# Merging the first two blocks of an eight-core convolution, attention and filter kernel

## The chip, the cores and the metric

The kernel runs as one program on the 8 cores of one Trainium2 chip. Each core computes half of one of four images (the even or the odd tokens of its output), so pairs of cores share an image's first part. The metric is device microseconds (us) of the slowest core for one launch. Engines are written PE (TensorE), DVE (VectorE), ACT (ScalarE), POOL (GpSimd) and SP (SyncE); PEld is the weight load of PE.

## The reference

Three layers on x of 4 x 128 channels x 64 x 64 in float32. The change touches only how the first one starts:

```python
red = einsum('bchw,oc->bohw', x, w_reduce) + b_reduce      # x is the group-normed input, 32 groups
ker = einsum('bohw,ko->bkhw', red, w_span) + b_span        # 7x7 taps for 8 groups, at each pixel
out = einsum('bgckhw,bgkhw->bgchw', patches, ker)          # dilated by 2, padded by 6
x = x + out                                                # layer 0, an involution
t = t + attention(layernorm(t))                            # windows of 64 tokens, 4 heads
t = t + filters(layernorm(t))                              # long filters and 3 taps, 4 experts
weights = y_hard - y_soft + y_soft                         # the gates: softmax of 4 logits and its argmax
```

## The kernel before

The program consists of blocks. In a block each engine has its own list of instructions and meets the others only at semaphores, and at the end of a block all engines meet. The first block (lines 267 to 424) loads and prepares. The second (from line 513) makes the group norm's factors and the whole involution. The later blocks hold the attention, the spectrum and the filters.

First block. SP issues all loads in one list (L271 to L285): the reduce weights and bias, the span weights three times over (L274), the span bias (L275), x in four parts (L277), the gates' four small inputs (L278 to L282), then the attention's weights (L283 to L285). POOL writes constants, the frames of the strips and zeroes of the tap table (L335, 98 x 6414). DVE (L392 to L424) scales the reduce weights by their rows' norms (L394 to L402), scales the transposed span weights (L407, L409), counts the statistics of x part by part (bn_stats, L389, two of them for each part), and has the gates' first four operations (L419 to L422) between the second and third part. ACT does the exponential, a copy of the attention's transposed weights and two roots.

Second block, start. SP loads the expert matrices m_raw (L520), of which two fit. DVE aggregates the statistics (L815, L817), PE averages over groups (L592, L594), ACT takes the root (L720), DVE ends the chain with the factors (L827, L829). Then DVE scales the span table and writes it in two halves of half precision (L833 to L846) and copies it to 16 places of the tap table (L853). Meanwhile POOL and ACT write the normed strip of the first unit (L543, L724) and POOL goes on to the second strip and to `angles` (L563 to L574), the arguments of cosines that are needed later.

The involution has four units, each a quarter of the pixels. For each unit PE makes `reduce` (L608), ACT and DVE take it out (L737, L893; DVE makes the low part), PE makes `kernels` for 8 channel groups (L625) into two halves of psW, DVE (and for unit 0 ACT too) takes them out (L904, L731), and then in 8 rows PE transposes `windows` (L641) and multiplies (`involve`, L659), which DVE adds to X (L915). All kernels of unit 0 come ahead of its rows; those of later units lie between the rows of the unit before. The order is written out by hand: `reduce` of the next unit stands behind row 1, its kernels in rows 3 to 7. Between DVE's take-outs of the kernels of unit 0 stand the remaining gate operations (L861 to L879), `gate_made` at their end.

Beside this ACT weighs the loaded matrices by the gates (L756) at fixed rows, and POOL sums them (`expert_sum`, L553 to L559) in the order j, sign. There are two strip buffers, so strip 2 can only be written when the windows of unit 0 have all been read (a wait at L540); POOL's list has it behind the four sums of j = 0 and 1, at the start of unit 1's sums (L581), and strip 3 behind those of j = 2 and 3. Each strip after the first is three POOL instructions (224, 1920 and 224 columns); the first is two, of 224 and 960, with two more on ACT.

```python
for u in range(UNITS):
    if u and u + STRIPS - 1 < UNITS:
        strips(u + STRIPS - 1)
    for j in range(u * M_CHUNKS // UNITS, (u + 1) * M_CHUNKS // UNITS):
        expert_sum(j, 0)
        expert_sum(j, 1)
```

## Time and profile before

| what | us |
|---|---|
| median of 3 runs | 518.15 (516.83 to 518.55) |
| the profiled execution | 523.29 |
| its span, on core 1, the slowest | 521.7 |
| spans of the other cores | 506.7 to 514.4 |
| granted TensorE clock, core 1 and the others | 0.918; 0.933 to 0.940 |
| first `involve` of core 1 starts at | 55.98 |
| last block of layer 0 ends on core 1, about | 175.7 |

Times in the profile count from the first instruction of the core. The profiled execution took 1.6 us more than its longest span and 5.1 us more than the median. A timeline row gives start, duration, engine, line, operation, output and inputs, how many were merged, and in brackets the idle time of the engine just before and what ended it.

### The profile page before, as it was taken

Reading aid. Unit: us, or ns where it says so; the run is one execution under the profiler, and the core shown is the slowest. Engines: PE = TensorE matmul, PEld = TensorE weight load, DVE = VectorE, ACT = ScalarE, POOL = GpSimd, SP = SyncE. Lnnn points to the kernel's source line nnn. Section 1 sums busy time; section 2 is a strip of 40 time slices with the busy share of each in tenths; the row PEclk is TensorE's granted clock in tenths of the full one; section 3 lists DMA queues with packets and bytes.
Section 4 is the critical chain, followed back from the end, with each engine's and each line's share of the span. In section 5 each row is a group of like instructions: output and inputs, shape, how many; then the busy total and the mean of one; then the engine's idle time right before and its main releaser. Section 6 shows DMA issues by size and latency. Waiting matters only on the chain.

```text
span 521.7 us, 15556 instructions; the slowest of 8 cores (506.7 to 521.7 us)
## 1 busy us (share of the span) xinstructions
PE 422.4 (81%) x6127; PEld 323.6 (62%) x6127; DVE 345.6 (66%) x577; ACT 280.6 (54%) x438; POOL 147.0 (28%) x151
## 2 busy tenths in 40 slices
PE   0235886978785598898748998799999999999997
PEld 0124674757574255455535433388888888888876
DVE  4688384867578378748784884867777777777602
ACT  0343572848643356556445982656666666666512
POOL 7389058685420055111200794000000000000000
PEclk9995798999888599989987999689999999999999
DMA  5400042333200001959995455989979899980002
GB/s 146 111 22 1 3 131 77 111 98 89 80 3 2 22 1 32 285 175 271 279 168 121 163 198 155 154 160 170 175 167 171 166 165 171 181 178 10 1 0 82
DMA packets 50338, 61.25 MB, mean 117 GB/s; under 512 B 6650, under 2 KB 45148, under 8 KB 47964
## 3 DMA queue, kind: packets, MB, share of 16 engines
q1 hardware_dynamic: 50268, 60.27, 50.6%
q8 instruction: 50, 0.82, 0.7%
q14 instruction: 20, 0.16, 0.1%
HBM read 40.33 MB, written 19.92 MB: 115 GB/s over the span
## 4 chain that ended last, share of the span: by engine, by line
PE 47%; DVE 8%; issue 5%; ACT 4%; DMA 1%; SPq 1%; POOL 0%; DVEq 0%; ACTq 0%; POOLq 0%
PE psZT L1633 24%; PE psS L1615 5%; PE psZT L1615 3%; PE psZT L1654 2%; PE psS L1497 2%; PE psZT L1356 1%; PE psZT L1438 1%; DVE shared L2097 1%; DVE red L1873 1%; PE psS L1391 1%; PE psZT L1407 1%; PE psS L1555 1%; PE psZT L1373 1%; DVE red L1880 1%; DVE f_m L1947 1%
## 5 line engine op out<-in xcount | busy, mean ns | idle before, releaser
L1633 PE MATMUL psZT<-shared,M 128*128 128x256 f16 x1152 | 141.7, 274 | 0.6 <-DVE shared L2097 0.6
L1633 PEld LDWEIGHTS psZT<-shared,M 128*128 128x128 f16 x1152 | 112.8, 98 | 15.7 <-issue 1.3
L2097 DVE SCALAR_TENSOR_TENSOR shared<-psS,scales,shared 128x1024 f16<-128x1024 f32 x64 | 81.3, 1281 | 32.2 <-ACT shared L1837 32.2
L1837 ACT ACTIVATE shared<-psS,scales 128x1024 f16<-128x1024 f32 x64 | 70.8, 1115 | 47.9 <-PE psS L1615 34.4
L2097 DVE SCALAR_TENSOR_TENSOR shared<-psZT,scales,shared 128x1024 f16<-128x1024 f32 x32 | 41.0, 1282 | 15.4 <-ACT shared L1837 15.3
L744 ACT ACTIVATE win<-psX 100x512 f32<-100x512 f32 x64 | 35.0, 593 | 23.5 <-PE psX L641 23.5
L1837 ACT ACTIVATE shared<-psZT,scales 128x1024 f16<-128x1024 f32 x32 | 35.7, 1115 | 22.0 <-PE psZT L1615 16.2
L1322 POOL TENSOR_SCALAR_AFFINE_SELECT shared<-shared 64x1024 f32<-64x1024 f32 x16 | 18.8, 1177 | 86.6 <-ACT shared L1693 85.9
L641 PE MATMUL psX<-weights,strip 128*100 128x128 f32 x256 | 39.2, 300 | 4.8 <-issue 2.5
L1615 PE MATMUL psS<-filt_room,U 96*128 96x256 f16 x256 | 39.9, 280 | 2.7 <-DMA U<-ufreq 2.2
L904 DVE COPY wide<-psW 100x1024 f32<-100x1024 f32 (+1 forms) x32 | 33.9, 1087 | 8.8 <-PE psW L625 7.3
L641 PEld LDWEIGHTS psX<-weights,strip 128*100 128x100 f32 x256 | 30.8, 141 | 7.7 <-issue 6.2
L625 PE MATMUL psW<-red,taps 98*128 98x64 f16 x512 | 22.5, 205 | 13.7 <-DVE wide L904 7.0
L553 POOL TENSOR_TENSOR M<-M 128x512 f32<-128x512 f32 x16 | 23.0, 1437 | 37.9 <-ACT M L756 37.9
L659 PE MATMUL psM<-wide,win 100*32 100x32 f32 x2048 | 26.5, 203 | 7.0 <-issue 4.5
L659 PEld LDWEIGHTS psM<-wide,win 100*32 100x32 f32 x2048 | 22.4, 115 | 14.4 <-issue 14.3
L1615 PEld LDWEIGHTS psS<-filt_room,U 96*128 96x128 f16 x256 | 25.2, 99 | 8.5 <-issue 4.9
L625 PEld LDWEIGHTS psW<-red,taps 98*128 98x128 f16 x512 | 19.5, 105 | 15.7 <-issue 15.0
L1615 PE MATMUL psZT<-filt_room,U 96*128 96x256 f16 x128 | 20.1, 280 | 2.2 <-DVE shared L2097 2.2
L1391 PEld LDWEIGHTS psS<-shared 32*64 32x64 f32 x512 | 8.0, 140 | 19.2 <-issue 19.0
L608 PE MATMUL psW<-strip,wrT 128*96 128x256 f32 x32 | 12.1, 538 | 8.3 <-POOL strip L543 8.3
L915 DVE SCALAR_TENSOR_TENSOR X<-psM,span_m,X 128x256 f32<-128x256 f32 x32 | 15.4, 481 | 5.1 <-PE psM L659 3.3
(242 smaller groups left out, 734.8 us busy)
## 6 DMA issues: line engine op xcount, KB each, us to landing
filt<-filt_room SPq DMA_DIRECT2D x16, 768.0 KB, 8.5
filt_room<-filt SPq DMA_DIRECT2D x48, 256.0 KB, 5.8
raw<-m_raw SPq DMA_DIRECT2D x16, 512.0 KB, 4.2
filt_room<-filt SPq DMA_DIRECT2D x48, 128.0 KB, 5.1
ufreq<-shared SPq DMA_DIRECT2D x48, 128.0 KB, 2.1
U<-ufreq SPq DMA_DIRECT2D x48, 128.0 KB, 3.1
U<-ufreq SPq DMA_DIRECT2D x48, 64.0 KB, 3.5
X<-x SPq DMA_DIRECT2D x4, 512.0 KB, 7.7
```

The costliest lines, as they stand in the source:

```text
L553: nc.gpsimd.tensor_tensor(half_m[:, n % 2], part[:, 0:2], part[:, 2:4], ALU.add).then_inc(paired, 1)
L625: last = nc.tensor.matmul(psW[:, (cl + 1 + g) % 2, at * BLKS:(at + 1) * BLKS], taps_all[:, tap:tap + P], red[:, cl % 2, at * BLKS:(at + 1) ...
L641: last = nc.tensor.transpose(psX[0:WINP, nb * P:(nb + 1) * P], flat[:, nb, 40 * r:40 * r + WINP], ident[:])
L659: last = nc.tensor.matmul(bank[32 * ct:32 * ct + 32, :, r % 2 * 4:r % 2 * 4 + 4, nb * 4:nb * 4 + 4], win[:, r % 2, nb, 32 * ct:32 * ct + 3 ...
L744: nc.scalar.activation(win[:, r % 2, 4 * half:4 * half + 4].rearrange("p n c -> p (n c)"), psX[0:WINP, half * CH:(half + 1) * CH], ACT.Cop ...
L904: nc.vector.tensor_copy(band[:, cl % 2, :, g, 0:mine], src[:, :, 0:mine]).then_inc(w_out, 1)
L915: nc.vector.scalar_tensor_tensor(out=xv, in0=psM[:, q % 2, g * 256:(g + 1) * 256].rearrange("p (m x) -> p m x", m=8), scalar=span_m[:, 4 + ...
L1322: nc.gpsimd.affine_select(out=rows, in_=rows, compare_op=ALU.is_ge, fill=NEG, base=0, pattern=[[0, NPAIR * HEADS], [-1, WIN]], channel_mul ...
L1615: last = nc.tensor.matmul(slots_c[n % SLOTS_C][:, wl * COLS:(wl + 1) * COLS], U[0:ROWS_UF, s, w, q * P:(q + 1) * P], moving, start=True, s ...
L1633: last = nc.tensor.matmul(psZ[:, s, 0:2 * XS], M[:, mh, q, k * P:(k + 1) * P], Y[:, s, yh, q, 2 * k:2 * k + 2].rearrange("p r x -> p (r x) ...
L1837: nc.scalar.activation(dst, src, ACT.Copy, scale=scales[:, 0:1]).then_inc(y_hi, 1)
L2097: nc.vector.scalar_tensor_tensor(out=low, in0=src, scalar=scales[:, 0:1], in1=high, op0=ALU.mult, op1=ALU.subtract).then_inc(y_lo, 1)
```

## The change

The first block is gone and its work stands at the head of the second. SP's list: the small weights (the span weights once, not three times, DVE makes three of it: `ws_thrice`), x, the attention's weights, and right behind them the expert matrices. The gates' four loads are issued by ACT. DVE starts with zeroing 3712 of the 6414 tap columns, then does the gates' first operations, the reduce weights and the statistics. The chain of statistics takes the span table's scaling into its gaps. DVE copies 11 of the 16 places of the tap table and ACT 5. All gate operations stand ahead of `reduced_low` of unit 0, which is split in two halves, as is its ACT part. POOL writes strip 0, waits for the gates, and only then writes strip 1 and the angles. Strip 2 moves ahead of the second sum of j = 1, strip 3 ahead of the second sum of j = 3.

```diff
@@ the first block, removed; its loads, constants, transposes and statistics return below @@
-                    for n in range(3):
-                        sp.dma_start(ws_raw[:, :, n], w_span.rearrange("(t r) o -> r t o", r=98)).then_inc(cw_in, 16)
...
@@ sync @@
+                    sp.dma_start(ws_once[:], w_span.rearrange("(t r) o -> r t o", r=98)).then_inc(cw_in, 16)
+                    sp.dma_start(ws32[3 * CR:KROWS, :], bass.AP(b_span.tensor, 0, [[0, 2], [1, GC * TAPS]])).then_inc(cw_in, 16)
+                    for n in range(X_LOADS):
+                        sp.dma_start(X[:, 0, n * T // X_LOADS:(n + 1) * T // X_LOADS], x[:, n * T // X_LOADS:(n + 1) * T // X_LOADS]).then_inc(x_in[n], 16)
+                    sp.dma_start(w_raw[:, 0:3], w_qkv.rearrange("(t p) c -> p t c", p=P)).then_inc(weights_in, 16)
...
@@ gpsimd @@
+                    nc.gpsimd.memset(taps_all[:].bitcast(F32)[:, VECTOR_ZEROES:], 0.0).then_inc(tap_zero, 1)
...
-                    for u in range(STRIPS):
-                        strips(u)
+                    strips(0)
+                    pool.wait_ge(gate_made, 1)
+                    strips(1)
                     angles()
                     for u in range(UNITS):
-                        if u and u + STRIPS - 1 < UNITS:
-                            strips(u + STRIPS - 1)
                         for j in range(u * M_CHUNKS // UNITS, (u + 1) * M_CHUNKS // UNITS):
                             expert_sum(j, 0)
+                            if j % 2 and u + STRIPS < UNITS:
+                                strips(u + STRIPS)
                             expert_sum(j, 1)
@@ tensor, after the matmuls of the statistics @@
+                    pe.wait_ge(weights_in, 48)
+                    for t in range(4):
+                        last = nc.tensor.transpose(psA[:, t], w_raw[:, t], ident[:])
+                    last.then_inc(wT_ready, 1)
+                    pe.wait_ge(wr_ready, 1)
...
@@ scalar @@
+                    act.dma_start(gate_in[:, 0], bass.AP(log_weights.tensor, 0, [[0, P], [1, NE]])).then_inc(gate_ld, 16)
...
+                    act.wait_ge(logits, 1)
+                    nc.scalar.activation(gate_t[:, 2], gate_t[:, 1], ACT.Exp).then_inc(expd, 1)
...
+                    act.wait_ge(wT_ready, 1)
+                    nc.scalar.activation(weights[:, 3:7], psA[:], ACT.Copy).then_inc(wT_out, 1)
+                    act.wait_ge(ws_ready, 1)
+                    act.wait_ge(tap_zero, 2)
+                    for at in range(VECTOR_PLACES, 16):
+                        last = nc.scalar.activation(table_place(at), table, ACT.Copy)
+                    last.then_inc(tap_ready, 1)
@@ reduced, of ACT; reduced_low of DVE is split alike @@
+                        if u == 0:
+                            act.wait_ge(red_mm, 1)
+                            nc.scalar.activation(red[0:3 * CR, 0, 0:CH], psW[0:3 * CR, 0, 0:CH], ACT.Identity,
+                                                 bias=bred_n[:]).then_inc(red_hi, 1)
@@ vector @@
+                    nc.vector.memset(taps_all[:].bitcast(F32)[:, 0:VECTOR_ZEROES], 0.0).then_inc(tap_zero, 1)
...
+                    dve.wait_ge(gate_ld, 64)
+                    link(nc.vector.tensor_tensor(gate_t[:, 0], gate_in[:, 0], gate_in[:, 1], ALU.add))
...
+                    dve.wait_ge(cw_in, 64)
+                    nc.vector.tensor_copy(ws_raw, ws_once[:].rearrange("p t (n o) -> p t n o", n=1).to_broadcast([98, 4, 3, CR])).then_inc(ws_thrice, 1)
...
+                    count_x(0)
+                    dve.wait_ge(ws_T, 1)
...
+                    dve.wait_ge(span_bc, 1)
+                    link(nc.vector.tensor_scalar(span_m[:, 2:3], psM[:, 1, 0:1], 1e-30, None, ALU.max))
...
+                    link(nc.vector.tensor_scalar(ws32[:], ws32[:], span_m[0:KROWS, 3:4], SPAN_SCALE, ALU.mult, ALU.mult))
                     dve.wait_ge(gvar, 1)
...
+                    for at in range(VECTOR_PLACES):
                         last = nc.vector.tensor_copy(table_place(at), table)
...
+                    soft_gate()
+                    largest_gate()
+                    for i in range(NE):
+                        one_hot(i)
+                    hard_gate()
                     reduced_low(0, 0)
                     for g in range(GC):
                         kernels_out(0, 0, g)
-                        if g == 0:
-                            soft_gate()
...
```

## Rows read from the trace of the kernel before

**Rows 1.** The page of core 1: its span.

```profile
span 521.7 us, 15556 instructions; the slowest of 8 cores (506.7 to 521.7 us)
```

**Rows 2.** Timeline of core 1, first block.

```profile
4.43 0.40 SPq L275 DMA_DIRECT2D wide<-b_span  x1
...
7.09 0.28 DVE L394 TENSOR_REDUCE rnorm<-wide 96x1 f32<-96x128 f32 x1 [7.09 <-DMA wide<-b_span]
...
7.91 5.45 POOL L335 MEMSET taps<- 98x6414 f32 x1
...
8.79 4.64 DVE L401 TENSOR_SCALAR wide<-wide,rnorm 96x128 f32<-96x128 f32 x1
...
16.76 0.13 DVE L419 TENSOR_TENSOR gate_t<-gate_in 128x4 f32<-128x4 f32 x1
...
17.69 2.47 DVE L389 BATCH_NORM_STATS2 bn<-X 128x6 f32<-128x512 f32 x4 [0.20 <-DVE gate_s L422]
```

**Rows 3.** Timeline of core 1, from the second block's start to the tap table.

```profile
22.43 0.15 DVE L817 COPY dstat<-cstat 128x1 f32<-128x1 f32 x1
...
25.78 1.28 ACT L720 ACT_TABLE_LOAD   x1 [4.40 <-DVE dstat L825]
...
27.75 0.16 DVE L829 SCALAR_TENSOR_TENSOR dstat<-dstat 128x1 f32<-128x1 f32 x1
...
28.39 0.47 DVE L836 TENSOR_SCALAR wide<-wide,span_m 98x392 f32<-98x392 f32 x1
...
30.46 3.70 PE L608 MATMUL psW<-strip,wrT 128*96 128x256 f32 x8 [5.02 <-POOL strip L543]
...
31.05 2.52 DVE L846 SCALAR_TENSOR_TENSOR wide<-wide,low_row 98x392 f16<-98x392 f16 x1 [0.19 <-DVE wide L843]
...
33.74 3.98 DVE L853 COPY taps<-wide 98x392 f16<-98x392 f16 x16 [0.17 <-DVE wide L846]
```

**Rows 4.** Groups by shape, 27.5 to 30.4 us: busy, mean ns, idle before.

```profile
L543 POOL TENSOR_SCALAR strip<-X,dstat 128x960 f32<-128x960 f32 x1 | 1.5, 1477 | 0.0
```

**Rows 5.** Timeline of core 1, kernels of unit 0 and its first rows.

```profile
37.76 1.28 DVE L893 SCALAR_TENSOR_TENSOR red<-psW,bred_n,red 32x1024 f16<-32x1024 f32 x1
...
42.91 1.01 PE L625 MATMUL psW<-red,taps 98*128 98x64 f16 x16 [0.72 <-DVE wide L904]
...
45.92 2.88 DVE L872 TENSOR_TENSOR gate_t<-gate_t,gate_s 128x1 f32<-128x1 f32 x1
...
54.02 1.93 PE L641 MATMUL psX<-weights,strip 128*100 128x128 f32 x8
...
55.98 1.08 PE L659 MATMUL psM<-wide,win 100*32 100x32 f32 x64
...
59.60 2.33 PE L608 MATMUL psW<-strip,wrT 128*96 128x256 f32 x8
```

**Rows 6.** Windows of core 1: length, busy per engine, clock, DMA share, GB/s.

```profile
39.15:55.98 16.83, 9.67 (x137) 8.50 (x137) 13.46 (x27) 5.38 (x9) 11.99 (x7) 0.50 0.00 1
...
59.57:87.47 27.90, 20.52 (x720) 17.01 (x712) 18.34 (x21) 16.77 (x36) 17.56 (x16) 0.98 0.33 98
```

**Rows 7.** Waits of core 1, 60 to 180 us: total, times, longest.

```profile
PE psW L608 <- POOL strip L543: 3.3, 1, 3.3
```

**Rows 8.** Timeline of core 1 around the third `reduce`.

```profile
75.32 0.74 POOL L555 TENSOR_TENSOR M<-M 128x256 f32<-128x256 f32 x1
...
82.08 5.16 POOL L543 TENSOR_SCALAR strip<-X,dstat 128x224 f32<-128x224 f32 x3
...
87.50 3.70 PE L608 MATMUL psW<-strip,wrT 128*96 128x256 f32 x8 [3.25 <-POOL strip L543]
...
114.95 2.36 PE L608 MATMUL psW<-strip,wrT 128*96 128x256 f32 x8
```

**Rows 9.** DMA issues: count, size, median us from issue to landing.

```profile
X<-x SPq DMA_DIRECT2D x4, 512.0 KB, 7.7
...
gate_in<-log_weights SPq DMA_DIRECT2D x1, 2.0 KB, 8.1
```

More of the change, by code:

```diff
@@ new lines, in _ @@
+                    nc.gpsimd.memset(one_row[:], 1.0).then_inc(consts, 1)
+                    nc.gpsimd.memset(low_row[:], 0.0).then_inc(low_rows, 1)
+                    nc.gpsimd.memset(halves[:, 0:1], 0.0).then_inc(half_rows, 1)
+                    nc.gpsimd.memset(halves[:, 1:2], 1.0).then_inc(half_rows, 1)
+                    nc.gpsimd.memset(taps_all[:].bitcast(F32)[:, VECTOR_ZEROES:], 0.0).then_inc(tap_zero, 1)
+                    gv = gn_avg[:].rearrange("p (g r) -> p g r", r=GN_CH)
@@ new lines, in _ @@
+                    nc.gpsimd.memset(gn_avg[:], 1.0 / GN_CH).then_inc(ident0, 1)
+                    pool.wait_ge(ident0, 2)
+                    nc.gpsimd.affine_select(out=gv, in_=gv, compare_op=ALU.is_ge, fill=0.0, base=0,
+                                            pattern=[[-GN_CH, P // GN_CH], [0, GN_CH]],
+                                            channel_multiplier=1).then_inc(ident0, 1)
+                    pool.wait_ge(low_rows, 1)
+                    pool.wait_ge(ident0, 3)
+                    nc.gpsimd.memset(low_row[CR:2 * CR], -1.0).then_inc(low_rows, 1)
@@ new lines, in _ @@
+                    nc.gpsimd.memset(averager[:], 1.0 / P).then_inc(consts, 1)
+                    nc.gpsimd.memset(eps_col[:], EPS).then_inc(consts, 1)
+                    pool.wait_ge(half_rows, 2)
+                    pool.wait_ge(low_rows, 3)
+                    pool.wait_ge(consts, 5)
+                    for n in range(4):
+                        for g in range(2):
+                            nc.gpsimd.memset(halves[32 * n:32 * n + CG, g:g + 1], 1.0 - g).then_inc(half_rows, 1)
+                            pool.wait_ge(half_rows, 3 + 2 * n + g)
@@ L524, in _ @@
+                    edges = (strip[:, :, :, 0:3], strip[:, :, :, 35:38], strip[:, :, 0, 3:35, 0:3], strip[:, :, 7, 3:35, 7:10])
+                    for n, edge in enumerate(edges):
+                        nc.gpsimd.memset(edge, 0.0).then_inc(frame, 1)
+                        pool.wait_ge(frame, n + 1)
                     nc.gpsimd.memset(red[3 * CR:KROWS], RED_SCALE).then_inc(bias_rows, 1)
@@ L593, in _ @@
                     pe.wait_ge(gn_b, 1)
[L594 removed]
+                    nc.tensor.matmul(psM[:, 0, 0:B], gn_avg[:], dstat[:, 2], start=True, stop=True).then_inc(gvar, 1)
+                    pe.wait_ge(weights_in, 48)
+                    for t in range(4):
+                        last = nc.tensor.transpose(psA[:, t], w_raw[:, t], ident[:])
+                    last.then_inc(wT_ready, 1)
+                    pe.wait_ge(wr_ready, 1)
                     def reduce(b, d):
@@ L609, in reduce @@
                                                     start=True, stop=True, skip_group_check=True)
+                            if u == 0 and m == 1:
+                                last.then_inc(red_mm, 1)
                         last.then_inc(w_mm, 1)
@@ L810, in link, with count_x @@
                         dve.wait_ge(v1, n[0])
+                    def count_x(n):
+                        dve.wait_ge(x_in[n], 16)
+                        for c in range(n * NCH // X_LOADS, (n + 1) * NCH // X_LOADS):
+                            last = nc.vector.bn_stats(bn[:, 0, c], X[:, 0, c * CH:(c + 1) * CH])
+                        last.then_inc(counts, 1)
+                    dve.wait_ge(gate_ld, 64)
+                    link(nc.vector.tensor_tensor(gate_t[:, 0], gate_in[:, 0], gate_in[:, 1], ALU.add))
@@ L813, in _ @@
+                    dve.wait_ge(wr_T, 1)
+                    nc.vector.tensor_copy(wrT[:], psV[:, 2, 0:3 * CR]).then_inc(wr_ready, 1)
+                    count_x(1)
+                    dve.wait_ge(span_maxT, 1)
+                    nc.vector.tensor_reduce(span_m[0:1, 1:2], psV[0:1, 1, 0:KROWS], AX.X, ALU.max).then_inc(span_max, 1)
+                    count_x(2)
+                    count_x(3)
                     dve.wait_ge(counts, X_LOADS)
-                    for b in range(B):
-                        last = nc.vector.bn_aggr(cstat[:, b], bn[:, b])
```

259 lines of the change are left out of this document (96 added, 163 removed).

## The prediction

> **What bounds the kernel now.** I began with the spans and clocks of the cores, then the timeline of the slowest one from 0 to 100 us, then its waits and windows. The changed code ends with layer 0, near 176 of 521.7 us [rows 1]. What follows starts after all engines have met and is the same code, so a microsecond saved ahead of that point should be one saved at the end. The question is what sets the end of layer 0, and it is a chain through four places.
>
> First, the start. DVE's scaling of the reduce weights, 96x128, takes 4.64 us and ends when POOL's 5.45 us memset of the tap table does, at 13.4; nothing of DVE behind it can run, so the statistics of x, for which x is there, come late [rows 2]. They end at 20.16, and the averages are only ready at 22.58, because all engines meet in between [rows 2, 3].
>
> Second, the statistics' chain, 22.58 to 27.91 (the end of L829); it holds a table load of 1.28 us on ACT [rows 3]. I call 27.91 T.
>
> Third, from T to the first kernels, 11.24 us: the strip (PE starts `reduce` at T+2.55), the span table, whose last step takes 2.52 us under POOL's long strip, 16 copies in 3.98, then DVE's take-out, 1.28, ending 39.04 [rows 3, 5].
>
> Fourth, the kernels of unit 0, 16.83 us of which PE is busy 9.67 at a granted clock of 0.50, that is 1.2 GHz [rows 6]. DVE's gate operations stand between its take-outs, and one of them on a single column lasts 2.88 us beside POOL's angles [rows 5].
>
> After that a unit takes 27.9 us, with PE busy 20.5 [rows 6]; in each no engine is full, and at the third `reduce` PE stands 3.25 us for POOL's strip [rows 7, 8].
>
> **The change part by part.** All terms are for core 1 in the profiled execution of 523.29 us, 5.1 above the median.
>
> *Start, to the averages.* SP's six small loads had landed at 7.09, 2.3 us after the last was issued [rows 2]. Two loads fewer put the last of them and x about 1 us earlier. DVE now first waits for the gates' loads. Before, they took 8.1 us, queued behind x [rows 9]. On ACT's own queue they have nothing ahead; four issues take about 2.9 us from 1.06 as SP's did, so with those 2.3 us behind them I put the landing at 6.2. This value is between 6 and 12 (four issues and the old 8.1), and I take the lower as nothing of ACT's queue is in front. DVE's zeroes (3712 of 6414 columns, at most 4.6 us at the 1.25 ns a column of L893, [rows 5]) are over by then, and so are POOL's, 2702/6414 x 5.45 = 2.3 us. Then in order: four gate operations 0.93 (16.76 to 17.69), the tripling 0.5 as the nearest row L836, the reduce weights 2.0 (7.09 to 8.79 and the two scalings unhindered, about 0.3), eight statistics at 0.62 = 5.0, the span table's scaling and maximum and two small copies 1.8, aggregation and copy 0.65 [rows 2, 3]. That is 10.9, so the averages are ready at 17.1 instead of 22.58: **-5.5**. If x's last part lands after 15 DVE waits for it, up to 1 us. The expert matrices are now loaded behind x from about 9 us instead of 21.7; they are not needed before the gates, and lie behind x in the same queue, so I cost them at nothing.
>
> *Chain.* 5.33 us less the table load, since the roots of the gate inputs have it loaded in the same block: 1.28. Two of DVE's small span steps stand before it may read the root, 0.1 [rows 3]. **-1.2**; T comes at 21.2. The attention weights' transposes and ACT's copy lie beside POOL's strip.
>
> *T to kernels.* PE's `reduce` again starts at T+2.4, as POOL's 1.48 us piece and the one of 224 columns are unchanged [rows 4]. DVE begins the table 2 us sooner after T, but now under strip 0: ready at T+2.7. Eleven copies at 0.25 take 2.7, ACT does five beside them, then come 16 gate operations at 0.27 = 4.3, now on the path, and two halves of the take-out, 1.4: PE starts its kernels at T+11.4 against 11.24, **+0.2** [rows 3, 5]. If the table step is free of POOL it is 0.5 less. The Trainium skill (SBUF — State Buffer, "SBUF: two separate sides") states that DVE and GpSimd hold a shared port pair for a whole instruction, exclusively. By that DVE's half-precision steps could also hold strip 0 back by one of their instructions, an estimate of +0.5 on the sum. The long DVE row at 8.79, released as the memset ended, agrees [rows 2].
>
> *Kernels of unit 0.* Without gates between them and with POOL out of the way, PE's own 1.01 us a group at 1.2 GHz covers DVE's take-out of half a group and ACT's. Eight groups and the 1.93 us of windows make 10.0 for 16.83: **-6.8** [rows 5, 6].
>
> *Clock.* The granted clock was 0.50 over the kernels, with PE idle 7.2 of 16.8 us; with PE busy from 54.02 on, the `reduce` at 59.60 takes 2.33 us where the first took 3.70 [rows 3, 5, 6]. PE will now be busy without gaps from the first kernel on. If the clock returns within the kernels, 4 groups, a set of windows and two rows run faster, 2.7 us; if as late as now after `involve`, 0. I take **-1.0**, nearer to none: the nearest row, windows and `involve` at 54.02 and 55.98, is still at the lower level with PE busy already.
>
> *Strip 2.* Its three instructions, 5.16 us, start at 82.08 and PE waits 3.25. Moved ahead of the second sum of j = 1, they start behind 75.32 + 0.74, six microseconds sooner, and end 3 us before PE asks. The wait goes, and with it the slow `reduce` after it (3.70 for 2.36): **-4.6** [rows 7, 8]. The sum moved behind the strip holds a buffer that ACT wants two rows later, so ACT is late next, if anything. Strip 3 had no wait; moving it is nothing.
>
> *POOL.* Strip 1 waits for the gates, to T+9.8, and the angles after it end about T+26 to T+31 (18 us as now beside DVE, 13 without). The first `involve` is at T+21.4, its first sum is ready 8 us later, so POOL is late by 0 to 2 us and catches up. No cost.
>
> Sum: -5.5 - 1.2 + 0.2 - 6.8 - 1.0 - 4.6 = **-18.9**, from 523.29 to 504.4, and from the median 518.15 to 499.3.
>
> **The rivals.**
> *Gates' loads late.* DVE's first wait is now for them, and everything of DVE stands behind. If they land with x, near 12, the averages come at 22 and the start gives 0.5, not 5.5: 504.3. For: 128 rows of 16 bytes each on engines that x fills from 6 us on. Against: they are issued first. The Trainium skill (DMA: Bandwidth & Descriptors, "Issuing engines are not separate DMA queues") says that the queues of SP and ACT run on the same 16 engines and interleave; this would still bring small loads in long before x. Chance 0.10.
> *Strip 2 still late.* POOL's start on the sums slips by strip 1 and the angles, or the strip again runs 5.16 beside DVE's cosines and later than thought: the 4.6 stay, 503.9. Against: 3 us of slack. 0.10.
> *Dies in the wait for x, or shared ports.* The merging does not do what it says: x's last part binds the averages at 19 to 20, and POOL's frame memsets hold DVE's weights as the large one did; 3 us lost, 502.3. 0.09, inside the likeliest's range.
> *The clock, and slower.* The denser start leaves PE at 1.2 GHz through the units. At that level windows take 1.93 for 1.06 and a row's products 1.08 for 0.76, a factor 1.66 on 20.5 us of PE work: +13.5 us a unit [rows 5, 6]. It decides from 1.4 units on; two units give 526. Against: the clock was 0.98 over the unit after the kernels and PE's gaps there do not grow [rows 6]. 0.03.
> *A little of several,* or noise that hides the clock's part, near 506 to 510: 0.03.
>
> **How the numbers follow.** The forecast, 499.3, holds 0.65, with its own range 495.5 to 503. The bottom: the clock's whole 2.7 and 0.5 each of the table step and x, 497; with the median's spread of 1.3 and cores that wait less, 495. The top: gates late with half of the strip's gain, 507. So 495 to 507. This kernel's runs tell apart about 0.3%, 1.6 us. Faster by more 0.96, slower 0.03 (the clock), the same 0.01.
>
> **What would show it.** In the changed profile: bn_aggr near 16.5; no table load between DVE's copy of the variance and the root; `reduce` 2.4 us after the factors; PE's kernels of unit 0 without gaps, about 8 us; `involve` near 42 to 43; no wait of PE for a strip at the third `reduce`; layer 0 ending near 157. It is wrong if DVE stands at the gates' loads past 8, if PE's kernels start later than T+12.5, if ACT waits for POOL's sums in unit 0, or if the later blocks grow by what layer 0 gives.

## The result and the profile after

The changed kernel takes 503.04 us, median of four runs (502.17 to 503.33), where the kernel before took 518.35 beside it (516.83 to 518.56): a ratio of 0.968 with an interval of 0.963 to 0.973. That is 15.3 us by the medians and 16.5 by the ratio; forecast were 18.9, to 499.3. The result is faster and inside the range of 495 to 507, 3.7 us above the forecast.

The page of the changed kernel gives the span of core 7, its slowest, where [rows 1] had core 1:

```profile
span 501.8 us, 15557 instructions; the slowest of 8 cores (491.9 to 501.8 us)
```

One core is a poor base for a difference: core 1 was in the execution before 2.9 us later at the end of layer 0 than the mean of the eight. So the table below has, for each stretch, the mean over the timelines of all eight cores. "aggr" is the start of the aggregation of the statistics (bn_aggr), T is the end of the factors, as in the prediction; kern is PE's first kernels, inv its first `involve`, red1 to red3 its `reduce` of units 1 to 3 (red2 is what the prediction calls the third `reduce`), next the first matmul behind layer 0. Each column after the first is the time from the mark before it; the last is the clock time at which layer 0 is over.

```
us, mean of 8 cores     aggr    to T   to kern  to inv  to red1  to red2  to red3  to next   next at
before                  22.74   5.95   11.28    16.66   3.40     27.41    26.85    58.52     172.80
after                   18.07   4.56   10.09     9.06   2.66     26.14    26.44    59.11     156.14
difference              -4.7    -1.4   -1.2     -7.6    -0.7     -1.3     -0.4     +0.6      -16.7
forecast                -5.5    -1.2   +0.2     -7.8 for both    -4.6 for both     0         -18.9
```

The execution profiled before (523.29) was among the slower ones of its kernel, but e10 below, which differs from it only in how the tap table is zeroed, was profiled at 521.90 and has the same stretches from T on within 0.2 us.

Layer 0 gained 16.7, and 15.3 to 16.5 came out at the end, so the assumption that what is saved ahead of the shared code is saved at the end held within one and a half microseconds. Of the forecast's terms one is far off, the strip.

The timeline of core 7, start (compare [rows 2]):

```profile
1.91 3.15 DVE L754 MEMSET taps<- 98x3712 f32 x1 [1.91 <-PEq L2109]
...
1.95 2.34 POOL L393 MEMSET taps<- 98x2702 f32 x1
...
8.23 0.17 DVE L772 TENSOR_TENSOR gate_t<-gate_in 128x4 f32<-128x4 f32 x1 [3.17 <-DMA flag<-flags]
...
9.64 0.36 DVE L778 COPY wide<-wide 98x384 f32<-98x384 f32 x1 [0.41 <-DMA wide<-b_span]
...
11.59 0.64 DVE L785 TENSOR_SCALAR wide<-wide,rnorm 96x128 f32<-96x128 f32 x1
...
15.81 2.45 DVE L768 BATCH_NORM_STATS2 bn<-X 128x6 f32<-128x512 f32 x4
18.37 0.37 DVE L803 BATCH_NORM_AGGREGATE cstat<-bn 128x2 f32<-128x48 f32 x1
```

The zeroes cost 3.15 and 2.34 us and are out of the way at 5.1. Then DVE stands 3.17 for the gates' loads and 0.41 for the small weights, and from 8.23 on it never waits for x on this core: ten microseconds of its own work lie between the first gate operation and the aggregation.

The same core from T (22.93) to the kernels and through unit 0 (compare [rows 3, 5]):

```profile
22.77 0.16 DVE L829 SCALAR_TENSOR_TENSOR dstat<-dstat 128x1 f32<-128x1 f32 x1
...
23.12 2.21 POOL L446 TENSOR_SCALAR strip<-X,dstat 128x224 f32<-128x224 f32 x2 [8.40 <-DVE dstat L829]
23.39 0.69 DVE L834 SCALAR_TENSOR_TENSOR wide<-wide,low_row 98x392 f16<-98x392 f16 x1 [0.19 <-DVE wide L832]
24.26 2.96 DVE L839 COPY taps<-wide 98x392 f16<-98x392 f16 x11 [0.17 <-DVE wide L834]
...
25.69 3.70 PE L531 MATMUL psW<-strip,wrT 128*96 128x256 f32 x8 [3.14 <-POOL strip L446]
...
31.61 3.50 POOL L446 TENSOR_SCALAR strip<-X,dstat 128x224 f32<-128x224 f32 x3 [6.27 <-DVE signed_gate L865]
...
32.14 0.74 DVE L886 SCALAR_TENSOR_TENSOR red<-psW,bred_n,red 32x512 f16<-32x512 f32 x1
33.03 1.09 PE L550 MATMUL psW<-red,taps 98*128 98x64 f16 x32 [1.93 <-DVE red L886]
...
39.94 1.93 PE L566 MATMUL psX<-weights,strip 128*100 128x128 f32 x8
...
41.79 0.77 PE L584 MATMUL psM<-wide,win 100*32 100x32 f32 x64
42.49 1.08 PE L566 MATMUL psX<-weights,strip 128*100 128x128 f32 x8
```

The chain has no table load left, the table's last step takes 0.69 us where it took 2.52, and the windows fall from 1.93 to 1.08 between 39.94 and 42.49: the clock is back before the second row. The windows view of the core, with columns as in [rows 6]:

```profile
33.03:41.79 8.76, 8.18 (x136) 7.39 (x136) 5.96 (x12) 5.27 (x9) 8.27 (x8) 0.61 0.01 2
...
44.22:69.82 25.60, 20.32 (x716) 17.08 (x713) 19.91 (x21) 16.72 (x36) 23.80 (x16) 1.00 0.36 107
69.82:97.02 27.20, 20.69 (x716) 17.39 (x713) 19.27 (x21) 17.49 (x38) 21.36 (x20) 0.99 0.34 99
```

PE idles 0.6 of 8.8 us in the kernels of unit 0, where it idled 7.2 of 16.8. Between 41 and 71 us no core's ACT waits for a sum of POOL. But the units after it have hardly become shorter, though the wait of [rows 7] is gone. The timeline around it:

```profile
59.86 4.70 POOL L446 TENSOR_SCALAR strip<-X,dstat 128x224 f32<-128x224 f32 x3
...
60.67 3.44 DVE L919 SCALAR_TENSOR_TENSOR XN<-XN 128x1152 f32<-128x1152 f32 x1
...
64.03 1.21 DVE L897 COPY wide<-psW 100x1024 f32<-100x1024 f32 x1
...
67.40 0.75 PE L584 MATMUL psM<-wide,win 100*32 100x32 f32 x64 [2.80 <-DVE wide L897]
...
69.82 2.33 PE L531 MATMUL psW<-strip,wrT 128*96 128x256 f32 x8
```

The strip is written early, 59.86 to 64.56, and the `reduce` at 69.82 waits for nothing. In its place PE waits 2.80 us for a take-out of the kernels (L897), which stands in DVE's list behind a cosine step (L919) of 3.44 us. The waits of that stretch name it too:

```profile
PE psM L584 <- DVE wide L897: 2.8, 1, 2.8
```

On the other seven cores this wait is 1.6 to 2.7, and the step L919 takes 3.37 to 3.44 on all eight.

### The profile page after: what moved, and what is told of

Its sections match the earlier page's. It is cut to its first block, busy times and chain, and to the rows that moved or that the text cites. A ratio compares the mean times of both kernels' runs of the same rounds, so it can differ in the third digit from the quotient of the medians.

```text
span 501.8 us, 15557 instructions; the slowest of 8 cores (491.9 to 501.8 us)
## 1 busy us (share of the span) xinstructions
PE 417.0 (83%) x6127; PEld 320.5 (64%) x6127; DVE 339.1 (68%) x575; ACT 281.3 (56%) x443; POOL 143.6 (29%) x151
## 4 chain that ended last, share of the span: by engine, by line
PE 50%; DVE 6%; issue 6%; ACT 4%; POOL 2%; POOLq 0%; ACTq 0%; DVEq 0%
PE psZT L1623 25%; PE psS L1605 5%; PE psZT L1605 3%; PE psS L1487 2%; PE psZT L1644 2%; PE psZT L1397 2%; PE psZT L1428 2%; PE psZT L1346 1%; PE psZT L1363 1%; PE psS L1381 1%; DVE shared L2087 1%; PE psZT L1352 1%; PE psZT L1414 1%; ACT shared L1786 1%; ACT shared L1770 1%
## 5 line engine op out<-in xcount | busy, mean ns | idle before, releaser
L1312 POOL TENSOR_SCALAR_AFFINE_SELECT shared<-shared 64x1024 f32<-64x1024 f32 x16 | 18.9, 1181 | 86.6 <-ACT shared L1683 85.8
L566 PE MATMUL psX<-weights,strip 128*100 128x128 f32 x256 | 36.0, 284 | 5.3 <-ACT win L695 3.2
L897 DVE COPY wide<-psW 100x1024 f32<-100x1024 f32 (+1 forms) x32 | 33.8, 1086 | 9.0 <-PE psW L550 8.7
L566 PEld LDWEIGHTS psX<-weights,strip 128*100 128x100 f32 x256 | 28.6, 133 | 7.4 <-issue 6.0
L456 POOL TENSOR_TENSOR M<-M 128x512 f32<-128x512 f32 x16 | 24.5, 1529 | 17.0 <-ACT M L707 16.9
L550 PE MATMUL psW<-red,taps 98*128 98x64 f16 x512 | 21.0, 201 | 5.0 <-issue 2.3
L550 PEld LDWEIGHTS psW<-red,taps 98*128 98x128 f16 x512 | 18.4, 102 | 6.8 <-issue 6.1
L1381 PEld LDWEIGHTS psS<-shared 32*64 32x64 f32 x512 | 8.0, 140 | 18.1 <-issue 17.9
L2101 DVE SCALAR_TENSOR_TENSOR xo<-psZT,alive,xo 128x256 f32<-128x256 f32 x8 | 3.9, 484 | 22.2 <-PE psZT L1644 22.2
L446 POOL TENSOR_SCALAR strip<-X,dstat 128x224 f32<-128x224 f32 (+2 forms) x11 | 14.0, 1285 | 16.6 <-DVE dstat L829 8.4
```

The costliest lines, as they stand in the source:

```text
L446: nc.gpsimd.tensor_scalar(strip[:, u % STRIPS, first:first + n, 3:35, col:col + cols], tokens(u, first, n, col, cols), dstat[:, 2], dstat[ ...
L456: nc.gpsimd.tensor_tensor(half_m[:, n % 2], part[:, 0:2], part[:, 2:4], ALU.add).then_inc(paired, 1)
L550: last = nc.tensor.matmul(psW[:, (cl + 1 + g) % 2, at * BLKS:(at + 1) * BLKS], taps_all[:, tap:tap + P], red[:, cl % 2, at * BLKS:(at + 1) ...
L566: last = nc.tensor.transpose(psX[0:WINP, nb * P:(nb + 1) * P], flat[:, nb, 40 * r:40 * r + WINP], ident[:])
L897: nc.vector.tensor_copy(band[:, cl % 2, :, g, 0:mine], src[:, :, 0:mine]).then_inc(w_out, 1)
L1312: nc.gpsimd.affine_select(out=rows, in_=rows, compare_op=ALU.is_ge, fill=NEG, base=0, pattern=[[0, NPAIR * HEADS], [-1, WIN]], channel_mul ...
```

## The experiments

All were made from the changed kernel, except two that were made from the one before, as their text says. Their marks, in the columns of the table above, with the median and the ratio to runs of the kernel before on the same chip. The last row is the changed kernel again, unedited, on one of those chips: it shows how far equal code spreads.

```
                               aggr   to T   to kern  to inv  to red1  to red2  to red3   us       ratio, interval
e1_strips_back                 19.12  4.58   10.09     8.90   2.52     27.37    27.27    506.30   0.973 0.969-0.977
e2_before_strips_ahead         23.08  5.97   11.29    16.51   3.38     26.45    26.63    518.63   0.997 0.994-1.001
e3_gates_between               19.34  4.57    9.15    16.41   3.89     27.32    26.75    511.88   0.986 0.980-0.992
e4_gate_ops_later              18.72  4.57   10.09     9.17   2.67     26.64    27.55    505.85   0.972 0.959-0.984
e5_gate_loads_sp               27.11  4.58   10.08     9.05   2.53     26.52    26.71    510.61   0.983 0.975-0.992
e6_cosines_later               18.49  4.57   10.09     9.17   2.84     24.84    28.42    504.91   0.973 0.967-0.978
e7_strip_no_wait               18.43  4.56   15.08     9.40   2.68     26.33    26.25    508.07   0.979 0.969-0.988
e10_before_split_zeroes        23.21  5.57   11.28    16.81   3.36     27.37    27.02    519.95   1.000 0.996-1.004
e11_cosines_free_rows          18.38  4.57   10.08     9.24   2.74     24.58    27.55    504.11   0.972 0.963-0.981
e14_gates_between_pool_waits   18.85  4.56    8.23    10.88   3.20     30.07    25.81    508.17   0.980 0.975-0.986
e15_gates_split                18.32  4.58    8.31     9.92   2.67     25.98    27.78    503.60   0.971 0.965-0.978
e16_changed_again              19.18  4.58   10.09     8.99   2.81     26.59    26.41    503.93   0.972 0.968-0.975
```

Five kernels have the same code from red1 on (after, e4, e5, e7, e16). They give 26.14 to 26.64 to red2, and 26.25 to 27.55 to red3, so half a microsecond tells something in the first of these columns and more than one is needed in the second.

The marks are the mean of one execution and the end is a median of the slowest cores, so the two need not move alike: e3 and e5 lose 11.0 and 9.2 us at the end of layer 0 and about 8 and 7 at the end.

**The strips alone, in both directions.**

```diff
                     for u in range(UNITS):
+                        if u and u + STRIPS - 1 < UNITS:
+                            strips(u + STRIPS - 1)
                         for j in range(u * M_CHUNKS // UNITS, (u + 1) * M_CHUNKS // UNITS):
                             expert_sum(j, 0)
-
-                            if j % 2 and u + STRIPS < UNITS:
-                                strips(u + STRIPS)
```

> The changed kernel with strips 2 and 3 put back behind the sums of a whole unit. Theory (the place of strip 2 is worth what the wait for it was, less what its meeting with DVE's cosines costs): PE waits about 3 us for the strip at the third reduce and the end comes 2 to 3 us later, near 505.5 us; the second to third reduce takes 27.5 us instead of 25.9. Rival (the shortfall of the forecast has nothing to do with the strip, and its place is worth the full 4.6): near 507.6. Rival (its place is worth nothing, as the cosines' delay eats it): 503.

The opposite edit in the kernel before:

> The kernel before with only strips 2 and 3 moved ahead of a second sum. Theory (the parts add up, this one alone is worth 1.5 to 3 us): 515.5 to 517, no wait of PE for the strip at the third reduce but one for DVE's take-out of kernels. Rival (worth 4.6 as forecast): 513.8. Rival (it works only with the other parts): 518.4.

With the strips back, red2 comes after 27.37 us, the old value, and PE's wait for the strip is there again, 2.2 us on core 2, its slowest (0.4 to 3.3 on the others):

```profile
65.93 1.36 DVE L918 SCALAR_TENSOR_TENSOR XN<-XN 128x1152 f32<-128x1152 f32 x1
...
71.23 4.69 POOL L446 TENSOR_SCALAR strip<-X,dstat 128x224 f32<-128x224 f32 x3
...
76.18 3.52 PE L530 MATMUL psW<-strip,wrT 128*96 128x256 f32 x8 [2.22 <-POOL strip L446]
```

So the move is worth 0.7 to 1.2 us up to red2 and at most another microsecond up to red3; at the end 506.3 stands against 503.93, with runs of the two that overlap (503.89 to 507.40 and 501.37 to 505.63). In the kernel before, the move alone gives 1.0 to red2, and no difference at the end that can be measured; the 1.5 to 3 us that I expected of it did not come. The term was 4.6 in the forecast.

**Where the rest of it went.** COSINES says in which rows of each unit DVE does a step of the cosines.

```diff
-            COSINES = ((6, 7), (0, 1, 2), (0, 1, 2, 6))
+            COSINES = ((), (0, 1, 2, 6, 7), (0, 1, 2, 6))
```

> The changed kernel with the first two of DVE's cosine steps moved out of unit 0 (rows 6 and 7) into unit 1, so that they don't meet strip 2. Theory (the first step, 3.44 us instead of 1.35 beside the strip, delays DVE's take-out of kernels and makes PE wait 1.6 to 2.8 us): the second to third reduce falls from 25.9 to about 24.5 and the end comes 1 to 1.5 us earlier, unless the steps collide with POOL's sums in unit 1 instead. Rival (PE's gaps there come from elsewhere): no change, 503.

```profile
62.98 3.53 POOL L446 TENSOR_SCALAR strip<-X,dstat 128x224 f32<-128x224 f32 x3
63.79 1.23 DVE L897 COPY wide<-psW 100x1024 f32<-100x1024 f32 x1
...
70.11 1.35 DVE L919 SCALAR_TENSOR_TENSOR XN<-XN 128x1152 f32<-128x1152 f32 x1
...
72.12 2.33 PE L531 MATMUL psW<-strip,wrT 128*96 128x256 f32 x8
```

This is core 4, the slowest. The same cosine step takes 1.35 where it took 3.44, the strip 3.53 where it took 4.70, and red2 comes after 24.84 us in the mean. Then the next unit takes 28.42, outside the spread of equal code, and the end stands where it stood, not 1 to 1.5 us earlier as expected. In rows 6 and 7 of unit 1 the steps now meet strip 3, and PE waits again for a take-out behind them, 1.91 us on core 4:

```profile
96.43 0.75 PE L584 MATMUL psM<-wide,win 100*32 100x32 f32 x64 [1.91 <-DVE wide L897]
```

A second version keeps them away from strip 3:

```diff
-            COSINES = ((6, 7), (0, 1, 2), (0, 1, 2, 6))
+            COSINES = ((), (0, 1, 2, 3), (0, 1, 2, 6, 7))
```

> The changed kernel with DVE's cosine steps only where no strip is written: none in unit 0, rows 0 to 3 of unit 1, rows 0, 1, 2, 6, 7 of unit 2. Theory (the meeting of cosines and strips costs PE its gap, in unit 0 now and in unit 1 in the run before this one): second to third reduce 24.8 us against 26.1, third to fourth 26.4 as in the changed kernel, end 1 us earlier, near 502. Rival (what one unit gives the next takes back, whatever the rows): third to fourth 28, no gain.

24.58 to red2, 27.55 to red3, 504.11 at the end. The first half of the theory is shown: it is the meeting of strip 2 with a cosine step in front of a take-out that takes 1.3 to 2.1 us of the strip's gain. It needs both. PE's waits for L897 between red1 and red2, as a mean of the cores, are 2.2 to 2.4 us in each of the seven kernels that have strip 2 ahead and the step in row 6 with POOL on time (after, e2, e3, e4, e5, e7, e16). They are 0.2 or less with the strip and no step (e6, e11) and with the step and no strip (e1, where the step takes 1.36 us, and the kernel before).

What takes it back in the next unit is in part the steps again. In e11 one of them now stands in row 3, ahead of the first take-outs, and on cores 1, 3, 5 and 7 PE waits 1.9 us in all for these:

```profile
74.34 1.65 DVE L925 TENSOR_SCALAR wave<-XN 128x1152 f32<-128x1152 f32 x1
...
77.26 0.63 PE L550 MATMUL psW<-red,taps 98*128 98x64 f16 x16 [0.94 <-DVE wide L897]
```

This is core 5. On the other four cores PE hardly waits for DVE there, but stands 5.1 to 6.4 us with nothing to wait for in the profile, where the cores of the changed kernel have 2.1 to 4.7 in this stretch. The cause of these stops is open. 27.55 is just the upper edge of equal code.

**The gates between the kernels.** First with POOL going on beside them, as before the change (e3, the whole edit below), then with POOL waiting for the gates (e14, without its first hunk):

```diff
                     strips(0)
-                    pool.wait_ge(gate_made, 1)
                     strips(1)
...
-                    soft_gate()
-                    largest_gate()
-                    for i in range(NE):
-                        one_hot(i)
-                    hard_gate()
                     reduced_low(0, 0)
...
                         kernels_out(0, 0, g)
+                        if g == 0:
+                            soft_gate()
+                        if g == 1:
+                            largest_gate()
+                        if 2 <= g < 2 + NE:
+                            one_hot(g - 2)
+                        if g == 2 + NE:
+                            hard_gate()
```

> The changed kernel with the 16 gate operations back between DVE's take-outs of the kernels, and POOL not waiting for them. Theory (DVE's gate operations stall beside POOL's angles and hold the kernels at the lower clock): PE starts its kernels about 4 us earlier, but they take 16 us instead of 8.8, and the end comes 3.5 to 5 us later, near 507. Rival (the kernels were quicker because of the merged start, not the gates' place): 499 to 503.

> The changed kernel with the 16 gate operations back between DVE's take-outs, but POOL still waiting for them ahead of strip 1. Against the run with the gates between and POOL not waiting (kernels 16.4 us) it tells whether DVE's load or POOL beside it made them long. Theory (POOL): kernels start 1 us earlier than in the changed kernel, as there, and take 10 to 12 us; POOL's list starts 8 us later and gives it back at the second strip. Rival (DVE's load alone and the lower clock): 15 to 16 us.

The kernels take 16.41 with POOL beside, 10.88 with POOL waiting, and 9.06 with no gate operations in them. Of the 7.4 us between the ends, 5.5 are POOL working beside the gates' small operations and 1.8 DVE's own load. In e3 the kernels start 0.9 us sooner after T and not the 4 that I expected: with POOL going on, the table's eleven copies take 6.22. The rows of e3 (core 7) and of e14 (core 2):

```profile
42.10 4.11 POOL L475 TENSOR_SCALAR XN<-XN 128x1152 f32<-128x1152 f32 x1 [0.16 <-POOL XN L473]
...
47.14 1.01 PE L549 MATMUL psW<-red,taps 98*128 98x64 f16 x16 [2.91 <-DVE wide L896]
...
52.88 1.95 PE L565 MATMUL psX<-weights,strip 128*100 128x128 f32 x8
```

```profile
42.48 1.01 PE L550 MATMUL psW<-red,taps 98*128 98x64 f16 x16 [0.18 <-DVE wide L897]
...
45.57 3.64 POOL L446 TENSOR_SCALAR strip<-X,dstat 128x224 f32<-128x224 f32 x3 [15.80 <-DVE signed_gate L865]
...
47.47 1.10 PE L566 MATMUL psX<-weights,strip 128*100 128x128 f32 x8
...
66.57 0.91 ACT L707 ACTIVATE M<-raw,gate 128x256 f32<-128x256 f32 x2 [7.65 <-POOL M L456]
```

In e3 the second windows still take 1.95, in e14 1.10: with the gaps gone the clock comes back a row earlier. But in e14 POOL starts strip 1 at T+18.2 instead of T+8.7, its angles and sums are late, and ACT, which also takes out the windows, waits for a sum, 7.6 to 8.1 us in all on every core. The unit up to red2 takes 30.07 instead of 26.14. So what the gates' place decides is when POOL is let go.

**POOL's wait for the gates, taken away alone.**

```diff
                     strips(0)
-                    pool.wait_ge(gate_made, 1)
                     strips(1)
```

> The changed kernel with only POOL's wait for the gates ahead of strip 1 taken out. Theory (DVE's two-input steps meet POOL's long strip again): the table's last step or the gate operations stretch from 4.4 to 7 us, and the kernels start 1 to 3 us later, 504 to 506. Rival (DVE's small steps pass POOL unhindered as at the head): 503, with POOL's sums earlier.

PE's kernels start at T+15.08 instead of T+10.09, more than the 1 to 3 us that I expected. DVE's copies are why, in the first place:

```profile
27.91 6.34 POOL L446 TENSOR_SCALAR strip<-X,dstat 128x224 f32<-128x224 f32 x5 [13.39 <-DVE dstat L828]
...
29.05 6.23 DVE L838 COPY taps<-wide 98x392 f16<-98x392 f16 x11 [0.17 <-DVE wide L833]
```

Eleven copies take 6.23 where they took 2.96, that is 3.3 of the 5.0; the rest lies in the gate operations that follow, one of which takes 0.78 for 0.16 beside POOL's angles. So the wait that the change adds for POOL gains 5 us.

**The start.**

```diff
-                    dve.wait_ge(gate_ld, 64)
-                    link(nc.vector.tensor_tensor(gate_t[:, 0], gate_in[:, 0], gate_in[:, 1], ALU.add))
...
                     nc.vector.tensor_reduce(span_m[0:1, 1:2], psV[0:1, 1, 0:KROWS], AX.X, ALU.max).then_inc(span_max, 1)
+                    dve.wait_ge(gate_ld, 64)
+                    link(nc.vector.tensor_tensor(gate_t[:, 0], gate_in[:, 0], gate_in[:, 1], ALU.add))
```

> The changed kernel with DVE's first four gate operations moved from its head to between the second and third part of x, the loads as they are. Theory (the gates' loads land at 7.0 to 8.5 us, later than my 6.2, and DVE stood idle before them with the weights' loads landed): DVE starts at the small weights' landing, the averages come 0.5 to 1.5 us earlier, near 17 on average, and so does the end. Rival (the small weights land no earlier than the gates' loads, both are slowed together): less than 0.3 us earlier.

Four cores aggregate at 17.2, no sooner than the best core of the changed kernel (17.16): on some x's parts then hold DVE for 0.3 to 0.5. On the other four the small weights were late too. Nothing is gained. DVE waits here for the small weights alone, and starts on them at 6.68 to 12.28; in the kernel before it was 6.80 to 7.32. So they came no sooner with two loads fewer.

The gates' four loads at the place in SP's list where they had been, behind x:

```diff
+                    sp.dma_start(gate_in[:, 0], bass.AP(log_weights.tensor, 0, [[0, P], [1, NE]])).then_inc(gate_ld, 16)
...
-                    act.dma_start(gate_in[:, 0], bass.AP(log_weights.tensor, 0, [[0, P], [1, NE]])).then_inc(gate_ld, 16)
```

> The changed kernel with the gates' four loads on SP behind x, while DVE still waits for them first. This measures what the rival of late loads would have cost. Theory (they then land with x, 16 to 18 us, and all of DVE stands behind them): the averages come 8 to 10 us later and so does the end, near 512. The rival as priced in the prediction (landing near 12): 5 us later, 508. If the small weights now land near 6 us instead of 8 to 9.6, it was the four loads of ACT's queue that slowed them.

They land between 16.4 and 19.6 instead of 7.1 to 8.7, the aggregation starts at 27.1 instead of 18.1, and the end moves to 510.6. That is the rival of late loads, and it costs 9.0 us at this place, not the 5 at which I priced it with a landing near 12. Whether the small weights come sooner without the four loads on ACT's queue, this run cannot show, as DVE turns to them only after the gates. Core 7 of this kernel:

```profile
17.69 0.16 DVE L772 TENSOR_TENSOR gate_t<-gate_in 128x4 f32<-128x4 f32 x1 [12.62 <-DMA flag<-flags]
```

And the memset alone, split in two and put first, in the kernel before with its two blocks:

```diff
                     nc.gpsimd.memset(halves[:, 1:2], 1.0).then_inc(half_rows, 1)
+                    nc.gpsimd.memset(taps_all[:].bitcast(F32)[:, 3712:], 0.0).then_inc(tap_zero, 1)
...
-                    nc.gpsimd.memset(taps_all[:].bitcast(F32), 0.0).then_inc(tap_zero, 1)
-                    pool.wait_ge(tap_zero, 1)
...
+                    nc.vector.memset(taps_all[:].bitcast(F32)[:, 0:3712], 0.0).then_inc(tap_zero, 1)
                     dve.wait_ge(cw_in, 96)
```

> The kernel before, with only the zeroing of the tap table changed as in the changed kernel: 3712 columns by DVE at its head, the rest by POOL early, the two blocks kept. It splits the gain of the start into its parts. Theory (POOL's memset held DVE, and after it the waits for the gates' loads behind x and the meeting of the engines take over): DVE's weights run at 7 to 9 us unhindered, but the aggregation comes only 1 to 2 us earlier than 22.7, since DVE then waits for the gates' loads and the attention's weights at 16.5 to 19; end 516.5 to 518. Rival (the memset was the whole loss of the start): aggregation near 18.3, end 514.

```profile
8.44 0.28 DVE L401 TENSOR_SCALAR wide<-wide,rnorm 96x128 f32<-96x128 f32 x1
17.90 0.16 DVE L419 TENSOR_TENSOR gate_t<-gate_in 128x4 f32<-128x4 f32 x1 [4.29 <-DMA flag<-flags]
23.12 0.37 DVE L815 BATCH_NORM_AGGREGATE cstat<-bn 128x2 f32<-128x48 f32 x1 [1.78 <-PEq L267]
```

The scaling takes 0.28 where it took 4.64 [rows 2], and nothing comes of it: DVE has gained its time only to stand 4.29 us for the gates' loads, which come behind x, and 1.78 us for the other engines at the end of the block. The aggregation is at 23.1 on this core, where I expected it 1 to 2 us earlier, and the end at 519.95 beside 520.01.

**A version in between.** Nine gate operations ahead of the kernels, seven behind the first take-outs, and the cosines as in e11:

```diff
-                    for i in range(NE):
-                        one_hot(i)
-                    hard_gate()
+                    one_hot(0)
+                    one_hot(1)
                     reduced_low(0, 0)
...
                         kernels_out(0, 0, g)
+                        if g < 2:
+                            one_hot(2 + g)
+                        if g == 2:
+                            hard_gate()
```

> A try at a better one: the changed kernel with the cosine steps in free rows as in the run of that name, and with 9 of the 16 gate operations ahead of DVE's take-out and 7 behind the first three take-outs of kernels; POOL waits for them as before. Theory (the take-out waits for the gates, not for ACT, by 1 to 1.5 us): kernels start at 9.0 after the factors instead of 10.1 and take 9.1 to 9.7; end 0.5 to 1 us ahead of the run with free rows alone, near 501 to 503. Rival (DVE's take-outs hold PE): kernels take 10.5, nothing gained.

The kernels start 1.8 us sooner after T and take 0.9 longer. POOL is let go at T+13.1, ACT waits 3.0 to 4.4 us for its sum, and the unit up to red2 takes 25.98 where e11 has 24.58. 503.60 is not to be told from 503.93, the changed kernel again:

> The changed kernel once more, unedited, as a yardstick: how far the end and the stretches of a core move between executions with no edit at all. Theory (what moves from run to run is the landing of the first loads and the third to fourth reduce): end 503 to 506; mean aggregation between 17.5 and 19, factors to kernels 10.1, kernels 9.1, second to third reduce 26.1 to 26.6, third to fourth anywhere from 26.3 to 27.5. If the second to third reduce also moves by 1 us or more, the gain of the strip's place and the loss to the cosines are not shown by the runs above.

## Why the prediction was right, and where it was not

**The start, -5.5, came as -4.7,** but my account of it named too little. I gave the long memset as what made the statistics late. e10 shows that it was one of three things in a row, each hidden behind the one before: the memset, the gates' loads behind x, and the meeting of the engines. The change removes all three, and so the sum, made from DVE's own work after its first wait, came near; what each of the three is worth was not separated. What I had wrong is the landing: 7.1 to 8.7 us over the eight cores, not 6.2. By the mark that I set for bn_aggr, 16.5, the miss is 1.6 (18.07); the term looks nearer because core 1, from which I subtracted, aggregated 0.8 ahead of the mean before. DVE's work after that wait is 9.7 to 10.2 us in the changed kernel, and up to 12 on single cores of other runs. In the unedited repeat a core whose loads let DVE start at 6.59 aggregated at 16.55, one at 8.30 at 18.19, and one at 11.62 at 22.79:

```profile
11.62 0.16 DVE L772 TENSOR_TENSOR gate_t<-gate_in 128x4 f32<-128x4 f32 x1 [6.55 <-DMA flag<-flags]
...
22.79 0.37 DVE L803 BATCH_NORM_AGGREGATE cstat<-bn 128x2 f32<-128x48 f32 x1
```

On core 2 of the same run DVE's tripling of the span weights takes 2.06 us for 0.36, beside a memset of POOL of 1.80 us, which the profile has begin 0.04 us after it:

```profile
10.09 2.06 DVE L778 COPY wide<-wide 98x384 f32<-98x384 f32 x1 [0.46 <-DMA wide<-b_span]
```

The rivals of late loads and of POOL's small memsets are thus not what the change did, but single cores see them.

**The chain, -1.2, came as -1.4:** the table load is gone.

**T to the kernels, +0.2, came as -1.2.** The parts named there add up to 11.1 to 11.2 and not to the 11.4 that I wrote, so 0.2 to 0.3 of the difference is my addition. Almost all of the rest is the table: its copies end at T+4.3, where T+2.7 and 2.7 us of copies had made 5.4. I had the last step (L834) come while POOL writes the piece of 960 columns and be held until its end. It came sooner, at T+0.5, in the piece of 224. The groups of POOL by shape on core 7, with busy time and mean ns of one, and then two rows of e4's core 1:

```profile
L446 POOL TENSOR_SCALAR strip<-X,dstat 128x960 f32<-128x960 f32 x1 | 1.7, 1681 | 0.0
L446 POOL TENSOR_SCALAR strip<-X,dstat 128x224 f32<-128x224 f32 x1 | 0.5, 547 | 8.4 <-DVE dstat L829 8.4
```

```profile
21.96 2.21 POOL L446 TENSOR_SCALAR strip<-X,dstat 128x224 f32<-128x224 f32 x2 [7.40 <-DVE dstat L829]
...
23.09 1.25 DVE L839 COPY taps<-wide 98x392 f16<-98x392 f16 x1 [0.17 <-DVE wide L834]
```

The 224 columns were over at 23.67, L834 0.4 us later, and the piece of 960 took 1.68 for the 1.48 of [rows 4], so it was held for 0.2. The first copy, which falls within the piece of 960, ends just behind it (24.34 for 24.17). So the meeting is there, and what I had wrong is which piece it is with. By the Trainium skill (SBUF — State Buffer, "SBUF: two separate sides") such instructions of DVE and GpSimd exclude each other at a shared pair of ports, and the one that started first keeps it to its end; the rows agree. The estimate from that rule, that strip 0 could cost half a microsecond more, is there with 0.2: PE's `reduce` starts at T+2.76, before at T+2.55. The added wait of POOL for the gates, in which I had seen neither cost nor gain, is what kept the other copies short; without it the term would have been +3.8 (15.08 for 11.28).

**The kernels and the clock, -7.8, came as -8.3:** 16.66 to 9.06, and 3.40 to 2.66 for the rows behind them. The clock did return, between the first windows (1.93) and the first `involve` (0.77 for 1.08). e3 and e14 bear out that the gates beside POOL made the gaps.

**The strip, -4.6, came as -1.7,** and this is the step that failed. I counted the wait (3.25) and the slow `reduce` after it (1.34), and wrote "ACT is late next, if anything". What was late next was DVE: moved six microseconds forward, the strip fell on DVE's cosine step, both ran long, and the kernels' take-out behind them held PE up to 2.8 us. In the mean of the cores a wait of 3.0 for POOL went and one of 2.3 for DVE came, and the `reduce` behind it fell from 3.29 to 2.58, not to the 2.36 of [rows 8]. The price of the rival that let the strip run beside the cosines was right in kind; I had it only make the strip itself late. e6 and e11 take the steps away and get the unit to 24.84 and 24.58, close to the 24.65 that 27.9 us less the wait of 3.25 gives, but the next unit gives much of it back, in part to the same steps at their new place, in part to stops of PE whose cause is open. That was no part of my reckoning.

**POOL and the later blocks** were costed at nothing. POOL's lateness in unit 0 cost nothing, as no ACT waited for its sums there; from red3 on the layer took 0.6 us longer, within what one stretch of 58 us spreads.

Against the marks that I set: there is no table load, `reduce` came at T+2.8 for 2.4 (before it was T+2.55), the kernels of unit 0 took 8.8 to 9.5 for 8, `involve` came at 41.8 for 42 to 43, and no PE waits for a strip at the third `reduce`. Two marks were missed: bn_aggr came at 18.07 for 16.5, and DVE stands at the gates' loads past 8 on five of the eight cores, which I had named as a sign of being wrong.

Layer 0 ended at 156.8 for 157 on the slowest core, and that is luck: the mark was set for core 1, 2.9 us later than the mean before. From the mean, 172.8, the forecast gives 153.9, and 156.1 came, 2.2 us more. Even these 2.2 are the rest of larger errors: the strip, the start and the code behind red3 lost 4.3 against the forecast, and the chain, the stretch from T to the kernels and the kernels themselves gained 2.1. At the end the distance is 3.7 us. The range held it, but the mechanism was right for the start, the chain and the kernels, and wrong for the strip and for what POOL's wait does.

## What to carry to other kernels

A wait that is removed is worth what is late next, and the next is to be looked for on every engine that the moved work will now run beside: here one of 2.3 us for DVE came in the place of one of 3.0 for POOL. An engine that is kept waiting can be a gain: holding POOL for 6 us while DVE made the table and gates saved 5 on the path, and holding it for 15.8 (e14) lost 4 in the next unit. And where a stall stands at the head of a list, ask whether another is hidden behind it; the memset was taken away alone for nothing.

## What the runs showed of the hardware

- The order in which DVE and POOL begin decides what a meeting costs. The table's last step took 0.69 us when it came in POOL's piece of 224 columns and 2.52 [rows 3] in one of 1920, which took 2.53; eleven copies took 2.96 us beside the rest of one piece and 6.23 beside a whole strip more.
- Small loads issued first on a queue of their own let DVE start between 7.1 and 8.7 us in one execution and between 6.6 and 11.6 in another, with eight cores loading. SP's small weights, with two loads fewer but four loads beside them on ACT's queue, came at 6.7 to 12.3 (e4), where the kernel before had 6.8 to 7.3. That the loads beside them are the cause is not shown.
- PE's 64 products of one row stop after 30 of them, with nothing to wait for in the profile, at the same place of the program: 0.94 to 2.04 us on the eight cores of the changed kernel, 0.94 to 1.76 in e11 and e6, and 0.2 to 0.8 on six cores of e15. Stops of this kind make 2.2 us from red1 to red2 and 3.6 from red2 to red3, as a mean of the cores of the changed kernel. The cause is open. The row is of core 4 of e6.

```profile
66.33 0.58 PE L584 MATMUL psM<-wide,win 100*32 100x32 f32 x34 [1.74 <-issue]
```
